# Gated cross-attention and mixture of experts on one core: the second step and the second tile table in another order

## Chip, cores and metric

The kernel runs on one core of a Trainium2 chip. The metric is the device time of one execution in microseconds (us). TensorE (PE) does matmuls and transposes, its weight loads are PEld; VectorE is DVE, ScalarE is ACT, GpSimd is POOL, and SP only issues DMAs and waits. The instructions of an engine start in program order. Between engines, and for a result that an engine reads back itself, order is kept by semaphores.

## The reference

```python
# x: 64 x 128 tokens x 128, ctx: 64 x 120 x 128, 8 experts, I = 256
x = x + tanh(g_xattn) * (softmax(LN(x) @ ctx.T / sqrt(128)) @ ctx @ W_out.T + b_out)
h = LN(x); n = LN(h) * ln_w + ln_b
logits = n @ router_w; e = argmax(logits); w = sigmoid(max(logits))
routed = (silu(n * w @ gate_w[e]) * (n * w @ up_w[e])) @ down_w[e]
shared = (silu(n @ sh_gate) * (n @ sh_up)) @ sh_down
x = x + tanh(g_ffn) * (h + routed + shared)
```

## The kernel before

**First phase.** The 64 sequences are 16 groups of four, two groups a pair, so 8 pairs. A loop of steps `c` works on three pairs at once: attention of pair `c-1` (its groups are `a` and `b`), the shared expert's first half of pair `c-2`, and routing plus the rest of pair `c-3`. Each engine has its own loop body with the same `c`, written by hand, so the order of the source is the order on the engine. Step 2 is the first with a shared expert: no routing yet, but the attention of groups 2 and 3, and the normalised rows of group 0 (`z_norm(0)`) that PE transposes (`z_transposes(0)`) and ACT copies to `xf_hi` and `xfT` (`copy_xf(0)`). DVE makes `xf_lo` from their difference (`xf_rest(0)`). PE then multiplies with the shared gate and up weights in two chunks (`shared_gate_up(0, 0)` and `(0, 1)`), ACT applies silu, DVE multiplies (`shared_hidden`). `keep_busy(n)` is `n` matmuls of 128 columns on constants whose result nobody reads.

In step 2 PE may transpose the context of group 3 only after `residual(1)` on DVE, which frees the bank; `residual(1)` comes at the end of step 1. The softmax of groups 2 and 3 on ACT waits for the maxima (`score_max`), and for `roots(2)`, which waits for `x_square(2)` on DVE; both ahead of the softmax in ACT's order, behind the silus.

**Routing.** Each token's row is scattered by POOL into a region of its expert in DRAM. `ranks` counts on PE, `choose` ahead of it on DVE gives the one-hot it needs.

**Second phase.** The rows are read back in 71 tiles of 128 tokens, two at a time: 36 tile pairs. Where a tile starts in DRAM and which expert it has stands in two tables that DVE computes with small operations: the first for tiles 0 to 23, in the last steps of the first phase, the second for tiles 24 to 70, within the first steps of the second phase. For each tile pair `c` of the loop PE does `z_transpose(c)`, `gate_and_up(c-1)`, `hidden_transposes(c-2)`, `down_products(c-3)`; DVE does `result(c-4)`, `xf_rest2(c)`, `routed_hidden(c-1)`, `hiddenT(c-2)`. `down_products(c-3)` waits for `result(c-4)`, which frees its bank. `experts_of_body` reads a word with the experts of eight tiles into registers of PE; for tile pairs 0, 4, 8, 12 and so on. SP loads the rows of a pair, up to eight ahead; those from pair 12 on wait for the second table (`s_rows`). POOL scatters the results to the output.

**The table's operations.** Each goes through `link`: it raises `s_tab` when done, and DVE waits for that right behind it. The parts are `tiles_counted`, `tiles_summed` (7 operations in the second table), `tiles_passed` (2 large ones), `tiles_placed` (3, and the signal to SP) and `tiles_experts` (5, and the signal to PE).

Of the kernel before, what the change touches and what calls it, by code (L numbers as in the profile page):

```python
# [25 lines left out]
def flamingo_kernel(nc, x, ctx_in, g_xattn, g_ffn, w_out, b_out, ln_w, ln_b, router_w,  # L26
# [35 lines left out]
    with ExitStack() as stack:  # L62
# [413 lines left out]
        def _(act):  # L476
# [237 lines left out]
        def _(dve):  # L714
# [231 lines left out]
            def early_rows():  # L946
                dve.wait_ge(s_free, EARLY_PAIR + 2)
                link(dve.tensor_copy(early_free[:, :], first_free[:, :]))

            def tiles_counted(t):  # L950

                steps, free = STEPS[t], early_free if t == 0 else first_free
                if t == 1:
                    dve.wait_ge(s_free, PAIRS + 1)
                link(dve.tensor_tensor(counts[:, :], free[:, :], region_at[:, :], ALU.subtract))
                link(dve.scalar_tensor_tensor(over[:, :, 0:steps],
                                              counts[:, :].rearrange("p (e a) -> p e a", a=1).to_broadcast([P, E, steps]),
                                              0.0 if t == 0 else float(P - 1),
                                              steps128[:, 0:steps].rearrange("p (a n) -> p a n", a=1).to_broadcast([P, E, steps]),
                                              ALU.add, ALU.is_ge))  # L960
                link(dve.tensor_reduce(n_tiles[:, :], over[:, :, 0:steps], AX_X, ALU.add))

            def tiles_summed(t):
                if t == 0:
                    link(dve.tensor_copy(cum[:, 0, E:2 * E], n_tiles[:, :]))
                else:
                    link(dve.tensor_tensor(cum[:, 0, E:2 * E], n_tiles[:, :], taken[:, :], ALU.subtract))
                for i, d in enumerate((1, 2, 4)):
                    link(dve.tensor_tensor(cum[:, i + 1, E:2 * E], cum[:, i, E:2 * E], cum[:, i, E - d:2 * E - d], ALU.add))
                if t == 0:  # L970
                    link(dve.tensor_scalar(cum[:, 3, E:2 * E], cum[:, 3, E:2 * E], float(EARLY), None, ALU.min))
                    link(dve.tensor_tensor(taken[:, :], cum[:, 3, E:2 * E], cum[:, 3, E - 1:2 * E - 1], ALU.subtract))
                    link(dve.tensor_tensor(skip[:, :], region_tile[:, :], cum[:, 3, E - 1:2 * E - 1], ALU.subtract))
                else:
                    link(dve.tensor_tensor(first_tile[:, :], region_tile[:, :], taken[:, :], ALU.add))
                    link(dve.tensor_tensor(skip[:, :], first_tile[:, :], cum[:, 3, E - 1:2 * E - 1], ALU.subtract))
                link(dve.tensor_tensor(skip_more[:, 0:E - 1], skip[:, 1:E], skip[:, 0:E - 1], ALU.subtract))

            def tiles_passed(t):
                n = COUNT[t]  # L980
                link(dve.tensor_tensor(past[:, 0:n], tile_no[:, 0:n].rearrange("p (t a) -> p t a", a=1).to_broadcast([P, n, E]),
                                       by_expert(cum[:, 3, E:2 * E], n), ALU.is_ge))
                link(dve.tensor_tensor(past_skip[:, 0:n], past[:, 0:n], by_expert(skip_more[:, :], n), ALU.mult))

            def tiles_placed(t):
                n, at = COUNT[t], FIRST[t]
                link(dve.tensor_reduce(tile_a[:, 0:n], past_skip[:, 0:n], AX_X, ALU.add))
                link(dve.scalar_tensor_tensor(tile_b[:, 0:n], tile_a[:, 0:n], skip[:, 0:1], tile_no[:, 0:n], ALU.add, ALU.add))
                link(dve.tensor_scalar(tile_row[:, at:at + n], tile_b[:, 0:n], float(P), float(E * REGION), ALU.mult, ALU.min))
                dve.engine_nop().then_inc(s_rows, 1)  # L990

            def tiles_experts(t):
                n, at = COUNT[t], FIRST[t] // BODY
                link(dve.tensor_reduce(tile_e[:, 0:n], past[:, 0:n], AX_X, ALU.add))
                link(dve.tensor_scalar(tile_a[:, 0:n], tile_e[:, 0:n], float(E - 1), None, ALU.min))
                link(dve.tensor_tensor(placed[:, 0:n // BODY, :], tile_a[:, 0:n].rearrange("p (w i) -> p w i", i=BODY),
                                       bit_place[:, :].rearrange("p (a i) -> p a i", a=1).to_broadcast([P, n // BODY, BODY]),
                                       ALU.mult))
                link(dve.tensor_reduce(body_experts_f[:, at:at + n // BODY], placed[:, 0:n // BODY, :], AX_X, ALU.add))
                link(dve.tensor_copy(body_experts[:, at:at + n // BODY], body_experts_f[:, at:at + n // BODY]))  # L1000
                dve.engine_nop().then_inc(s_table, 1)
# [35 lines left out]
            for c in range(1, PAIRS + 1):  # L1037
# [14 lines left out]
                if pair_live(routed):  # L1052
                    xf_rest(2 * routed)
                if pair_live(late):
                    top_logit(late)
                    hits(late)
                    hits_reversed(late)
                    first_hit(late)
                    choose(late)
                if pair_live(routed):  # L1060
                    shared_hidden(2 * routed, 0, attn)
                if c == 2:
                    score_max(a)
                    shared_hidden(2 * routed, 1, attn)
                if pair_live(c):
                    if c != 2:
                        x_stats(2 * c + 1)
# [10 lines left out]
                if c > 1:  # L1078
# [16 lines left out]
                if c == PAIRS:  # L1095
                    tiles_passed(0)
                    tiles_placed(0)
# [8 lines left out]
                row_scale(b)  # L1106
                z_root_square(attn)
# [3 lines left out]
                residual(b)  # L1111
# [98 lines left out]
        def _(pe):  # L1210
# [153 lines left out]
            for c in range(1, PAIRS + 1):  # L1364
# [5 lines left out]
                if pair_live(late):  # L1370
# [14 lines left out]
                if c == 2:  # L1385
                    shared_gate_up(0, 0, attn)
# [158 lines left out]
```

## Time and profile before

| | us |
|---|---|
| three runs, median | 309.34 (308.67 to 309.59) |
| profiled execution | 310.74 |
| its span, first to last instruction | 309.0 |
| PE busy | 284.8 (92% of the span) |
| DVE busy | 245.5 (79%) |
| ACT busy | 217.6 (70%) |
| POOL busy | 207.2 (67%) |
| mean granted clock of PE | 0.983 of full speed |

The profiled execution takes 1.74 us beyond its span, and 1.40 us more than the median. The first phase's steady steps run to about 165 us, the second phase from 188 us on. Line numbers are those of the kernel before.

### The profile page before, as it was taken

What the parts mean: (1) busy time and instruction counts of PE and PEld (TensorE: products, weight loads), DVE (VectorE), ACT (ScalarE), POOL (GpSimd) and SP (SyncE); (2) the same over time, 40 slices, a digit from 0 to 9 for tenths busy, and PEclk for the clock granted to TensorE, in tenths of its full rate; (3) what the DMA queues carried; (4) which work ended last, traced back from release to release, by engine and by line L of the source; (5) the groups of instructions that cost most, each with busy time, mean ns of one, the idle gap of its engine ahead of it and who ended that gap; (6) DMA issues with size and microseconds to landing.
All of it is one profiled execution on the core that took longest, in us unless ns stands there. A gap on an engine that the chain in (4) does not pass through costs nothing. (4 is left out here: it accounts for less than half of the span.)

```text
span 309.0 us, 7908 instructions
## 1 busy us (share of the span) xinstructions
PE 284.8 (92%) x2071; PEld 252.6 (82%) x2071; DVE 245.5 (79%) x913; ACT 217.6 (70%) x518; POOL 207.2 (67%) x316
## 2 busy tenths in 40 slices
PE   4888899999999999999899998998999999999960
PEld 4777798988989889889788797787988889889850
DVE  3667699799799898996999878988877778778750
ACT  3697887897898778978967985665575665665600
POOL 3242470687887987889875777637777665677773
PEclk9997999999999999999999999999999999999995
DMA  6999131062241252021122665534555444453110
GB/s 144 233 346 240 31 98 34 2 181 81 66 147 69 68 168 71 18 83 39 61 80 63 189 196 177 204 102 137 143 140 141 117 141 121 116 144 110 52 38 8
DMA packets 37451, 35.55 MB, mean 115 GB/s; under 512 B 4870, under 2 KB 33801, under 8 KB 37408
## 3 DMA queue, kind: packets, MB, share of 16 engines
q1 hardware_dynamic: 31776, 22.38, 28.5%
q0 software_dynamic: 5344, 12.66, 11.8%
q8 instruction: 19, 0.31, 0.4%
q14 instruction: 24, 0.20, 0.2%
q10 hardware_dynamic: 288, 0.00, 0.0%
HBM read 21.18 MB, written 14.30 MB: 115 GB/s over the span
## 5 line engine op out<-in xcount | busy, mean ns | idle before, releaser
L462 POOL DMA_INDIRECT out<-gate_up,res_token x71 | 71.1, 1002 | 33.7 <-issue 31.8
L418 POOL DMA_INDIRECT sorted_rows<-rows,pos x64 | 64.1, 1002 | 18.5 <-issue 18.1
L689 ACT ACTIVATE xf_hi<-bank,lnb,lnw 128x256 fp32r<-128x256 f32 (+1 forms) x36 | 20.3, 563 | 39.1 <-PE bank L1432 39.1
L1484 PE MATMUL bank<-down,probsT 128*128 x284 | 38.2, 277 | 1.8 <-DVE gate_up L1183 1.5
L1484 PEld LDWEIGHTS bank<-down,probsT 128*128 128x128 f32 x284 | 34.5, 192 | 3.2 <-issue 3.1
L702 ACT ACTIVATE act_s<-bank,srow 128x256 f32<-128x256 f32 x71 | 33.6, 474 | 3.3 <-PE bank L1457 2.8
L1166 DVE SCALAR_TENSOR_TENSOR n1T<-bank,srow,act_s 128x256 f32<-128x256 f32 x71 | 33.7, 482 | 1.9 <-ACT act_s L702 1.7
L406 POOL TENSOR_SCALAR rows<-x,base_scale,base_bias 128x128 f32<-128x128 f32 x56 | 28.6, 523 | 9.3 <-DVE base_bias L837 5.3
L385 POOL TENSOR_SCALAR n<-x_sb,root,x_bias 128x128 f32<-128x128 f32 x60 | 26.2, 460 | 12.3 <-DVE x_bias L755 12.3
L1457 PE MATMUL bank<-gate_up_lo,xf_hi 128*128 x71 | 31.2, 439 | 0.5 <-issue 0.5
L1344 PE MATMUL bank<-down,hid_s 128*128 128x128 f32 x256 | 31.6, 276 | 0.0
L1344 PEld LDWEIGHTS bank<-down,hid_s 128*128 128x128 f32 x256 | 30.1, 192 | 1.7 <-issue 1.5
L1150 DVE TENSOR_TENSOR xf_lo<-xfT,xf_hi 128x256 fp32r<-128x256 f32 (+1 forms) x36 | 15.2, 421 | 17.3 <-ACT xfT L691 16.7
L1457 PE MATMUL bank<-gate_up_hi,xf_hi 128*128 x71 | 28.1, 396 | 0.0
L1457 PE MATMUL bank<-gate_up_hi,xf_lo 128*128 x71 | 28.0, 395 | 0.0
L395 POOL TENSOR_SCALAR rows<-x,root,z_bias 128x128 f32<-128x128 f32 x28 | 12.5, 460 | 22.2 <-DVE z_bias L826 22.2
L524 ACT ACTIVATE act_s<-bank 128x512 f32<-128x512 f32 x32 | 18.0, 588 | 12.9 <-PE bank L1309 8.1
L1175 DVE COPY probsT<-bank 128x512 f32<-128x512 f32 (+1 forms) x36 | 24.2, 673 | 0.2 <-PE bank L1472 0.2
L853 DVE TENSOR_TENSOR hid_s<-bank,act_s 128x512 f32<-128x512 f32 x32 | 21.1, 680 | 2.4 <-ACT act_s L524 2.3
L1472 PEld LDWEIGHTS bank<-ident,n1T 128*128 128x128 f32 x142 | 17.6, 140 | 5.7 <-issue 0.5
L533 ACT ACTIVATE probs<-bank,neg_max 128x120 f32<-128x120 f32 x64 | 22.0, 366 | 0.0
L1472 PE MATMUL bank<-ident,n1T 128*128 128x128 f32 x142 | 21.5, 273 | 0.4 <-DVE probsT L1175 0.4
(157 smaller groups left out, 736.9 us busy)
## 6 DMA issues: line engine op xcount, KB each, us to landing
srow<-sorted_rows SPq DMA_DIRECT2D x71, 129.0 KB
x_sb<-in_x SPq DMA_DIRECT2D x16, 256.0 KB, 3.9
ctx_sb<-in_ctx SPq DMA_DIRECT2D x16, 240.0 KB, 4.1
sorted_rows<-filling SPq DMA_DIRECT2D x9, 129.0 KB
out<-gate_up,res_token POOLq DMA_INDIRECT x71
gate_up<-in_L_ffn_gate_w SPq DMA_DIRECT2D x1, 1024.0 KB, 8.4
gate_up<-in_L_ffn_up_w SPq DMA_DIRECT2D x1, 1024.0 KB, 10.9
sorted_rows<-rows,pos POOLq DMA_INDIRECT x64, 2.8
```

The source lines that it names most:

```text
L385: last = pool.tensor_scalar(n1[:, h, j, :], x_sb[:, g % X_RING, j, :], root[:, q % 2, t:t + 1], x_bias[:, q % 2, t:t + 1], ALU.mult, ALU.add)
L406: last = pool.tensor_scalar(rows[:, at + j, BASE:BASE + H], x1[:, slot, j, :], base_scale[:, slot, j:j + 1], base_bias[:, slot, j:j + 1], ...
L418: pool.indirect_dma_start(out=scratch, out_offset=bass.IndirectOffsetOnAxis(ap=pos[:, p % 2, t:t + 1], axis=0), in_=rows[:, GROUP * slot + ...
L462: pool.indirect_dma_start(out=out_rows, out_offset=bass.IndirectOffsetOnAxis(ap=res_token[:, n % RES_RING, i:i + 1], axis=0), in_=res[:, n ...
L533: last = act.activation(probs[:, h, j, 0:K], b_attn[g % 4][:, j * K:(j + 1) * K], ACT.Exp, bias=neg_max[:, h, j:j + 1], accum_out=probs[:, ...
L702: act.activation(act_r[:, i], b_gur[h][i][:, 0:I], ACT.Silu, scale=srow[:, slot, i, SCORE:SCORE + 1]).then_inc(t_act, 1)
L1166: dve.scalar_tensor_tensor(hid_r[:, h, i], b_gur[h][i][:, I:2 * I], srow[:, slot, i, SCORE:SCORE + 1], act_r[:, i], ALU.mult, ALU.mult).th ...
L1175: dve.tensor_copy(hidT_r[:, h, 0:tiles, :], b_hT[:, 0:tiles * I].rearrange("p (i m) -> p i m", i=tiles)).then_inc(t_hT, 1)
L1344: last = pe.matmul(zd_bank(g)[:, j * H:(j + 1) * H], hid_s[:, h, m, j * P:(j + 1) * P], down[:, E, m, :], start=(m == 0), stop=(m == CHUNK ...
L1457: last = pe.matmul(b_gur[h][i][:, :], xf[:, h, tile], w[:, bass.ds(experts[i], 1), :].rearrange("p a n -> p (a n)"), start=(k == 0), stop= ...
L1472: last = pe.transpose(b_hT[:, at:at + P], hid_r[:, h, i, m * P:(m + 1) * P], ident[:, :])
L1484: last = pe.matmul(b_dn2[:, i * H:(i + 1) * H], hidT_r[:, h, i, m * P:(m + 1) * P], down[:, bass.ds(experts[i], 1), m, :].rearrange("p a n ...
```

## The change

In step 2 PE does both scores ahead of `z_transposes(0)`, with eight constant matmuls ahead of the context of group 3 and eight more behind the transposes. ACT copies the context of group 3 ahead of `z_norm(0)`. DVE does both maxima and the moments ahead of the two `shared_hidden`, and in step 1 `residual(1)` ahead of the refinement of `z_root`. The word with the first experts is read ahead of `ranks(final)`. The table's wait moves from behind each operation to ahead of the next one of the table (`linked`), and the second table is spread.

```diff
@@ ACT
                 if c == 2:
                     copy_context(a)
+                    copy_context(b)
                     z_norm(0)
-                    copy_context(b)
                     copy_xf(0)
@@ DVE, tables
             def link(ins):
                 made[0] += 1
                 ins.then_inc(s_tab, 1)
+
+            def linked():
+
                 dve.wait_ge(s_tab, made[0])
@@ DVE, first phase
+                if c == 2:
+                    score_max(a)
+                    score_max(b)
+                    x_moments(2 * c)
+                    x_moments(2 * c + 1)
+                    x_square(c)
...
                 row_scale(b)
+                if c == 1:
+                    residual(b)
                 z_root_square(attn)
@@ DVE, second phase
             for c in range(1, TILE_PAIRS + 4):
                 if live2(c - 4):
                     result(c - 4)
+                if c == 4:
+                    tiles_added(1)
+                if c == 6:
+                    tiles_passed(1)
                 if live2(c):
                     xf_rest2(c)
                 if c == 1:
                     base(2 * final + 1)
+                if c == 3:
+                    tiles_left(1)
+                if c == 4:
+                    tiles_added(2)
                 if live2(c - 1):
                     routed_hidden(c - 1)
+                if c == 3:
+                    tiles_added(0)
+                if c == 5:
+                    tiles_skipped(1)
+                if c == 6:
+                    tiles_passed_skips(1)
                 if live2(c - 2):
                     hiddenT(c - 2)
-
-                if c == 3:
-                    tiles_summed(1)
-                if c == 5:
-                    tiles_passed(1)
-                if c == 6:
+                if c == 7:
                     tiles_placed(1)
-                if c == 7:
+                if c == 8:
                     tiles_experts(1)
@@ PE
+                if c == 2:
+                    keep_busy(8)
                 if c > 1:
                     context_transposes(b)
-                if c == 2:
-                    z_transposes(0)
...
                 if c == 2:
+                    z_transposes(0)
+                    keep_busy(8)
                     shared_gate_up(0, 0, attn)
...
-            ranks(final)
             pe.wait_ge(s_table, 1)
             words = {0: experts_of_body(0)}
+            ranks(final)
             z_transpose(1)
```

On PE, the head of step 2 before. `ctx_sb` is the context, `rows` the rows of group 0, `ctxT,n1T` the scores.

```order
L1231 MATMUL bank<-ident,ctx_sb 128x120 x8
L1282 MATMUL bank<-ident,rows 128x128 x4
L1242 MATMUL bank<-ctxT,n1T 128x120 x8
L1300 MATMUL bank<-xf_hi,gate_up_lo 128x512
L1301 MATMUL bank<-xf_hi,gate_up_hi 128x512
```

The same place in the changed kernel; `before,ones` are the constant matmuls.

```order
L1288 MATMUL bank<-ident,ctx_sb 128x120 x4
L1273 MATMUL bank<-before,ones 128x128 x8
L1288 MATMUL bank<-ident,ctx_sb 128x120 x4
L1299 MATMUL bank<-ctxT,n1T 128x120 x8
L1339 MATMUL bank<-ident,rows 128x128 x4
L1273 MATMUL bank<-before,ones 128x128 x8
L1357 MATMUL bank<-xf_hi,gate_up_lo 128x512
L1358 MATMUL bank<-xf_hi,gate_up_hi 128x512
```

The transposes of group 0 have moved behind the scores of groups 2 and 3.

On DVE, steps 3 and 4 of the second phase before. `cum`, `skip` and `first_tile` are the table; `gate_up<-bank,srow` is `result`, `xf_lo` is `xf_rest2`, `n1T` is `routed_hidden`, `probsT` is `hiddenT`.

```order
L1166 SCALAR_TENSOR_TENSOR n1T<-bank,srow,act_s 128x256 x2
L1175 COPY probsT<-bank 128x512
L967 TENSOR_TENSOR cum<-n_tiles,taken 128x8
L969 TENSOR_TENSOR cum<-cum 128x8 x3
L975 TENSOR_TENSOR first_tile<-region_tile,taken 128x8
L976 TENSOR_TENSOR skip<-first_tile,cum 128x8
L977 TENSOR_TENSOR skip_more<-skip 128x7
L1182 COPY res_token<-srow 128x2
L1183 TENSOR_TENSOR gate_up<-bank,srow 128x256
L1150 TENSOR_TENSOR xf_lo<-xfT,xf_hi 128x256
```

The same steps in the changed kernel.

```order
L982 TENSOR_TENSOR cum<-n_tiles,taken 128x8
L1214 SCALAR_TENSOR_TENSOR n1T<-bank,srow,act_s 128x256 x2
L987 TENSOR_TENSOR cum<-cum 128x8
L1223 COPY probsT<-bank 128x512
L1230 COPY res_token<-srow 128x2
L1231 TENSOR_TENSOR gate_up<-bank,srow 128x256
L987 TENSOR_TENSOR cum<-cum 128x8
L1198 TENSOR_TENSOR xf_lo<-xfT,xf_hi 128x256
L987 TENSOR_TENSOR cum<-cum 128x8
```

Between `hiddenT` and the next `result` stands nothing of the table any more; the last three operations (`first_tile`, `skip`, `skip_more`) have moved to step 5, ahead of `hiddenT`.

## Rows read from the trace of the kernel before

**Rows 1.** Windows, PE: stretch in us, its length, busy (instructions), granted clock, DMA share, GB/s.
```profile
45.00:165.00 120.00, 117.92 (x916) 1.00 0.25 77
188.00:299.00 111.00, 108.53 (x720) 1.00 0.43 126
```
**Rows 2.** Windows, PE, within step 2: same columns.
```profile
26.00:27.00 1.00, 1.00 (x7) 0.50 1.12 216
34.00:36.00 2.00, 0.58 (x6) 1.00 0.00 0
```
**Rows 3.** Timeline of step 2: start, length in us, engine, line, operation [idle before <-releaser].
```profile
22.57 0.16 DVE L805 TENSOR_TENSOR z_root<-z_root 128x4 f32<-128x4 f32 x1 [0.47 <-ACT z_root L569]
23.25 1.13 DVE L778 SCALAR_TENSOR_TENSOR x<-bank,row_inv,x_sb 128x128 f32<-128x128 f32 x4
23.43 1.64 ACT L577 ACTIVATE rows<-x,z_bias,z_root 128x128 f32<-128x128 f32 x4
24.52 0.60 PE L1231 MATMUL bank<-ident,ctx_sb 120*128 120x120 f32 x4 [1.66 <-DVE x L778]
25.13 1.02 PE L1282 MATMUL bank<-ident,rows 128*128 128x128 f32 x4
25.16 0.57 ACT L507 ACTIVATE ctxT<-bank 128x480 f32<-128x480 f32 x1
25.94 3.25 PE L1242 MATMUL bank<-ctxT,n1T 128*128 128x120 f32 x16
26.86 0.77 ACT L517 ACTIVATE xfT<-bank,lnb,lnw 128x512 f32<-128x512 f32 x1
28.10 0.67 DVE L844 TENSOR_TENSOR xf_lo<-xfT,xf_hi 128x512 fp32r<-128x512 f32 x1
29.96 0.63 PE L1304 MATMUL bank<-xf_lo,gate_up_hi 128*128 128x512 f32 x2
33.67 0.21 ACT L561 ACTIVATE ln_sq<-sq 128x12 f32<-128x12 f32 x1 [0.44 <-DVE sq L732]
35.54 0.70 PE L1262 MATMUL bank<-ident,probs 128*121 128x128 f32 x4 [1.42 <-ACT probs L533]
```
**Rows 4.** Timeline at the start of the second phase.
```profile
188.23 0.41 PE L1432 MATMUL bank<-ident,srow 128*128 128x128 f32 x2 [0.68 <-issue]
188.69 0.69 DVE L853 TENSOR_TENSOR hid_s<-bank,act_s 128x512 f32<-128x512 f32 x1
190.05 1.95 PE L1344 MATMUL bank<-down,hid_s 128*128 128x128 f32 x16
```
**Rows 5.** Windows, DVE, cut at the starts of `gate_and_up` 3, 5, 6, 7 and 17.
```profile
197.10:201.13 4.03, 3.79 (x16) 1.00 0.49 167
204.08:207.39 3.31, 3.24 (x9) 1.00 0.31 88
207.39:210.69 3.30, 3.19 (x10) 1.00 0.49 141
210.69:214.84 4.15, 3.97 (x14) 1.00 0.39 115
241.40:244.36 2.96, 2.33 (x7) 1.00 0.44 131
```
**Rows 6.** Timeline in steps 4, 5 and 18 of the second phase.
```profile
197.37 0.16 DVE L967 TENSOR_TENSOR cum<-n_tiles,taken 128x8 f32<-128x8 f32 x1
198.77 0.17 DVE L1182 COPY res_token<-srow 128x2 int32<-128x2 int32 x1
199.51 1.15 PE L1484 MATMUL bank<-down,probsT 128*128 x8 [0.30 <-DVE gate_up L1183]
201.14 0.50 PE L1457 MATMUL bank<-gate_up_lo,xf_hi 128*128 x1 [0.26 <-issue]
242.76 0.43 DVE L1150 TENSOR_TENSOR xf_lo<-xfT,xf_hi 128x256 fp32r<-128x256 f32 x1 [0.62 <-ACT xfT L691]
```
**Rows 7.** Line L990, the signal that the tables' rows are there: length, first and last start.
```profile
L990 DVEq ENGINE_NOP  x2: 14/14/14, 165.8 to 208.8; - x2
```

More of the change, by code:

```diff
@@ L947, in early_rows @@
                 dve.wait_ge(s_free, EARLY_PAIR + 2)
+                linked()
                 link(dve.tensor_copy(early_free[:, :], first_free[:, :]))
@@ L954, in tiles_counted @@
                     dve.wait_ge(s_free, PAIRS + 1)
+                linked()
                 link(dve.tensor_tensor(counts[:, :], free[:, :], region_at[:, :], ALU.subtract))
+                linked()
                 link(dve.scalar_tensor_tensor(over[:, :, 0:steps],
@@ L960, in tiles_counted, with tiles_left, tiles_added, tiles_skipped @@
                                               ALU.add, ALU.is_ge))
+                linked()
                 link(dve.tensor_reduce(n_tiles[:, :], over[:, :, 0:steps], AX_X, ALU.add))
             def tiles_summed(t):
+                tiles_left(t)
+                for i in range(3):
+                    tiles_added(i)
+                tiles_skipped(t)
+            def tiles_left(t):
                 if t == 0:
+                    linked()
                     link(dve.tensor_copy(cum[:, 0, E:2 * E], n_tiles[:, :]))
                 else:
+                    linked()
                     link(dve.tensor_tensor(cum[:, 0, E:2 * E], n_tiles[:, :], taken[:, :], ALU.subtract))
-                for i, d in enumerate((1, 2, 4)):
-                    link(dve.tensor_tensor(cum[:, i + 1, E:2 * E], cum[:, i, E:2 * E], cum[:, i, E - d:2 * E - d], ALU.add))
+            def tiles_added(i):
+                d = 1 << i
+                linked()
+                link(dve.tensor_tensor(cum[:, i + 1, E:2 * E], cum[:, i, E:2 * E], cum[:, i, E - d:2 * E - d], ALU.add))
+            def tiles_skipped(t):
                 if t == 0:
+                    linked()
                     link(dve.tensor_scalar(cum[:, 3, E:2 * E], cum[:, 3, E:2 * E], float(EARLY), None, ALU.min))
+                    linked()
                     link(dve.tensor_tensor(taken[:, :], cum[:, 3, E:2 * E], cum[:, 3, E - 1:2 * E - 1], ALU.subtract))
+                    linked()
                     link(dve.tensor_tensor(skip[:, :], region_tile[:, :], cum[:, 3, E - 1:2 * E - 1], ALU.subtract))
                 else:
+                    linked()
                     link(dve.tensor_tensor(first_tile[:, :], region_tile[:, :], taken[:, :], ALU.add))
+                    linked()
                     link(dve.tensor_tensor(skip[:, :], first_tile[:, :], cum[:, 3, E - 1:2 * E - 1], ALU.subtract))
+                linked()
                 link(dve.tensor_tensor(skip_more[:, 0:E - 1], skip[:, 1:E], skip[:, 0:E - 1], ALU.subtract))
@@ L980, in tiles_passed, with tiles_passed_skips @@
                 n = COUNT[t]
+                linked()
                 link(dve.tensor_tensor(past[:, 0:n], tile_no[:, 0:n].rearrange("p (t a) -> p t a", a=1).to_broadcast([P, n, E]),
                                        by_expert(cum[:, 3, E:2 * E], n), ALU.is_ge))
+            def tiles_passed_skips(t):
+                n = COUNT[t]
+                linked()
                 link(dve.tensor_tensor(past_skip[:, 0:n], past[:, 0:n], by_expert(skip_more[:, :], n), ALU.mult))
@@ L993, in tiles_experts @@
                 n, at = COUNT[t], FIRST[t] // BODY
+                linked()
                 link(dve.tensor_reduce(tile_e[:, 0:n], past[:, 0:n], AX_X, ALU.add))
+                linked()
                 link(dve.tensor_scalar(tile_a[:, 0:n], tile_e[:, 0:n], float(E - 1), None, ALU.min))
+                linked()
                 link(dve.tensor_tensor(placed[:, 0:n // BODY, :], tile_a[:, 0:n].rearrange("p (w i) -> p w i", i=BODY),
@@ L998, in tiles_experts @@
                                        ALU.mult))
+                linked()
                 link(dve.tensor_reduce(body_experts_f[:, at:at + n // BODY], placed[:, 0:n // BODY, :], AX_X, ALU.add))
+                linked()
                 link(dve.tensor_copy(body_experts[:, at:at + n // BODY], body_experts_f[:, at:at + n // BODY]))
+                linked()
                 dve.engine_nop().then_inc(s_table, 1)
@@ L1077, in _ @@
                     score_max(a)
-                if c > 1:
                     score_max(b)
@@ L1096, in _ @@
                     tiles_passed(0)
+                    tiles_passed_skips(0)
                     tiles_placed(0)
@@ L1110, in _ @@
                 z_scalars(a)
-                residual(b)
+                if c > 1:
+                    residual(b)
                 base_scalars(a)
```

10 lines of the change are left out of this document (6 added, 4 removed).

## The prediction

> **What bounds the kernel now.** I read the windows first. In the steady part of the first phase PE is busy 117.92 of 120 us, in the second phase 108.53 of 111 [rows 1]. PE sets the pace of both, so a faster DVE or ACT gives nothing there, and what can be won lies where PE waits or runs at a lower clock. The windows of step 2 show both: between 26 and 27 us the granted clock is 0.50, that is 1.2 instead of 2.4 GHz, and between 34 and 36 us PE is busy for only 0.58 of 2 us [rows 2]. Then the timeline of step 2 tells who waits for whom [rows 3], and the windows of the second phase, cut at the starts of `gate_and_up`, show that a tile pair takes 2.96 us when undisturbed, but 4.03, 3.31, 3.30 and 4.15 us where the second table is made [rows 5]. The last place is the start of the second phase, where PE stands idle for 0.68 us ahead of a transpose, released by nothing but its own queue [rows 4]: there it reads the word with the experts. The change touches these three places. Since PE is the bound before and behind each, a gain made there shifts all that follows.
>
> **Term 1, step 2.** Before: DVE was free at 22.57 - 0.47 = 22.10 but waited for ACT's root, did four small operations, and began `residual(1)` at 23.25. It took 1.13 us, and PE's context transposes, idle for 1.66 us, began at 24.52. `z_transposes(0)` at 25.13 and the 16 passes of both scores from 25.94 ran at half clock: 1.02 and 3.25 us. They ended at 29.19, gate and up came behind them, and the products with `xf_lo` began at 29.96 [rows 3].
>
> After, step by step. `residual(1)` runs from 22.10 to 23.23, the four small operations take 23.25 - 22.57 = 0.68 us behind it, so `z_bias` is ready at about 23.95, 0.6 us later than before. The context transposes begin at about 23.4 and take 0.60; ACT copies them in 0.57, until 24.6, then does `z_norm(0)` in 1.64, until about 26.2. Meanwhile PE does the scores. At the full clock their 16 passes take about 2.0 us, estimated as 3.25 less what the half clock added: of 3.25 us some 2.5 were at half, 3.25 - 1.25 = 2.0. They fit between 24.0 and 26.1, ahead of `z_transposes(0)`, which now costs at the full clock about 1.02 - 0.4 = 0.6 us and ends at 26.8. The two copies by ACT follow back to back; they ended 27.63 - 26.15 = 1.48 us behind the transposes and so end at 28.3. `xf_lo` (0.67) no longer waits for DVE's statistics, ends at 29.0, and PE's products with it begin at 29.05 instead of 29.96: 0.91 earlier. From there silu, the table load and the roots follow on ACT as before, and one more wait goes: ACT waited 0.44 us for `sq`, since the moments stood behind both `shared_hidden`; now they are done at about 31.1, before ACT's table load has ended. Hence the softmax, and PE's transposes of it that waited for it until 35.54, come 0.91 + 0.44 = 1.35 us earlier. What becomes late is `shared_hidden(0, 0)`, moved behind two maxima and the moments, by some 0.2 us; PE's second `values` waits for `shared_hidden(0, 1)`, but still has the softmax's wait of 1.42 us behind it as cover. The 16 constant matmuls stand in gaps of PE and cost nothing as long as `xf_hi` and the context come later than their end (about 0.6 us each group, ending at 23.4 and 27.4, against 23.4 and 27.6). I take 1.3 us. Bounds: 1.6 if the gaps close entirely; -0.2 if the half clock falls on gate and up instead, whose time from 27.6 to 30.6 it would double in part (1.5 us, what 3 us at half cost before, against 1.3 won).
>
> The row shows: PE idle for 1.66 us, and then the clock falls, while after the 1.42 us idle ahead of 35.54 it stays at 1.00 between 34 and 36 us [rows 2, 3]. The Trainium skill ("TensorE: Matmul & The Clock Gate", Part 1, the HAM clock gate) says that the gate judges by recent activity in a free-running window, so the same gap can be punished in one run and not in another. By that rule the filler makes the fall less likely, not impossible; it is a rival below, and its chance there is taken from the two gaps of this trace.
>
> **Term 2, the word of experts.** PE's gap of 0.68 us [rows 4] goes: the word is now read while PE still works on shared gate and up and then waits for the one-hot of `ranks`, and the first table has been ready since long before. So the transposes begin about 0.7 us earlier. But behind `gate_and_up(0)` stands `shared_down`, which waits for DVE's `hid_s`, and that ends at 188.69 + 0.69 = 189.38 whatever PE does; `shared_down` began at 190.05 - 0.23 (its weights load ahead) = 189.82. It can begin at 189.45, so 0.35 us are won, and the rest becomes a wait for DVE. Bounds: 0 (the read delays `ranks`, and with it the whole chain on DVE) and 0.68.
>
> **Term 3, the second table.** Four stretches before: 4.03 + 3.31 + 3.30 + 4.15 = 14.79 us against 4 x 2.96 = 11.84, an excess of 2.95 us [rows 5]. How it comes about shows in step 4: the seven sums run from 197.37 to 198.77, 1.40 us between `hiddenT` and the next `result`, and `down_products` waits for that `result` (0.30 by the row, 0.56 against the steady place) [rows 6]. So this place bears 1.40 - 0.56 = 0.84 us for nothing. The stall then uncovers the read of the next word: 4.03 - 2.96 = 1.07, 0.51 more than the stall, seen as PE's idle of 0.26 before 201.14 and the weights' load before it. The word of tile pair 12 and later ones are read inside undisturbed steps, at no cost.
>
> After, with DVE's idle of 0.62 us a step ahead of `xf_lo` [rows 6] and the 0.84 us in front of `result`:
> - Steps 3 and 4: two and two small operations, each of some 0.1 to 0.2 us and none between `hiddenT` and `result` but one behind it. No stall, and the read in step 5 is covered: 1.07 won.
> - Step 5: three dependent ones at 0.20 us, 0.6 ahead of `hiddenT`: under 0.84, no stall.
> - Step 6: the two large ones, 0.6 us each, one partly in the idle of 0.62. DVE comes out about 1.0 late: a stall of 0.2 where 0.35 was.
> - Step 7 and 8: the blocks `tiles_placed` and `tiles_experts` stand as before, one step later. They cost 0.34 (3.30 - 2.96) and 1.19 (4.15 - 2.96, with a word). The word of step 9 now follows the first block; where it is uncovered (0.5), it also gives the second block's `result` as much room, so the sum of both stays at 1.0 to 1.5; I count 1.05.
>
> That leaves an excess of 0.2 + 1.05 = 1.25, and 2.95 - 1.25 = 1.7 us won. A check by DVE's work: the four stretches hold 3.79 + 3.24 + 3.19 + 3.97 - 4 x 2.33 = 4.87 us of table; six steps offer 6 x 0.62 = 3.72 of idle and once 0.84. At least 0.3 us of excess stays, so 2.65 is the upper bound. The lower is 0.9: only the 1.07 of steps 3 to 5, less 0.2 of new stalls. The moved waits (`linked`) alone give about 0.03 us at each block's end; in the first table PE is the bound and hides it.
>
> **Sum.** 1.3 + 0.35 + 1.7 = 3.35 us. The profiled execution takes 310.74 (span 309.0), so it would become 307.4; the median of the runs is 1.40 us lower, 309.34, and becomes 306.0.
>
> **The rivals.**
> - A: as reckoned, 2.4 to 4.4 us won, 305.0 to 306.9. For it: each of the three waits is seen in a row, and PE is the bound on both sides. Chance 0.62.
> - B: the clock falls again within step 2, on gate and up, for about 3 us. It costs 1.5: 306.0 + 1.5 = 307.5. For it: it fell at this place before. Against: PE's gaps shrink from 1.66 to at most 0.5 us, and a gap of 1.42 went unpunished. Chance 0.12.
> - C: the table's operations now stand ahead of what PE waits for (`xf_lo`, `n1T`, `probsT`), stall steps 4 to 7 a little each and keep uncovering the words: term 3 gives 0.5 instead of 1.7: 307.2. For it: DVE is busy for 2.33 of 2.96 us in a steady step. Chance 0.14.
> - D: little or nothing won, within 0.9 us: the won time is given back at a transfer or at POOL, whose stores are not moved by terms 2 and 3: 308.9. Against: POOL has idle time later in the phase. Chance 0.07.
> - E: slower. The second table's rows reach SP a step later. Before, the signal came at 208.8 [rows 7], and pair 12 was transposed 3 x 2.96 - 0.2 = 8.7 us behind 214.84, at 223.5: 14.7 us of room. After, the signal comes one step (about 3.3 us) later in the program, so about 11 us are left. If issue and landing of pair 12 take longer than that, PE stands for the rest; from 11 + 3.35 = 14.4 us on the kernel is slower, at 16 us it takes 309.34 + 1.6 = 310.9. Against: the load also waits for `result(4)`, as before, which comes at about the same moment, and a steady pair needs its rows within less than eight steps. Chance 0.05.
>
> **How the numbers follow.** Time 306.0, that of A. Terms at their lower bounds sum to -0.2 + 0 + 0.9 = 0.7, at their upper ones to 1.6 + 0.68 + 2.65 = 4.9. All six at once is unlikely, so the range is 304.8 (4.5 won) to 308.2 (1.1 won); it holds A, B, C. A difference of 0.3%, 0.93 us, is about what a measurement of this kernel can tell. Faster by more: A, B and C, 0.88. Within: D, 0.07. Slower: E, 0.05.
>
> **What would show it.** Right: granted clock 1.00 from 14 us to the end of step 2; context transposes at about 23.4; the softmax transposes at about 34.2; no idle before the first `gate_and_up` and a wait for `hid_s` before `shared_down`; stretches of 2.96 us from `gate_and_up` 3 to 5, and of some 3.3 and 3.9 only in steps 8 and 9. Wrong: a clock of 0.50 anywhere in step 2 (B); PE waits for `xf_lo` or `n1T` in steps 4 to 7 (C); PE waits for `srow` at pair 12 (E); softmax transposes later than 35.

## The result and the profile after

| | before | after |
|---|---|---|
| median of the runs, us | 309.46 (308.67 to 311.05, 4 runs) | 306.5 (305.72 to 307.25, 4 runs) |
| profiled execution | 310.74 | 306.82 |
| its span | 309.0 | 305.1 |
| mean granted clock in it | 0.983 | 0.989 |

The ratio is 0.9908, 95% interval 0.9881 to 0.9936. Two later runs of the same kernel gave 0.9888 (0.9856 to 0.992) and 0.9902 (0.9871 to 0.9934). The median of 306.5 stands 0.5 us above the 306.0 forecast. But two of the terms that make up the forecast were sized wrongly, and the experiments below are about them.

Windows of the kernel after; columns are stretch, length, then busy time and instructions of PE, PEld, DVE, ACT and POOL, the granted clock, DMA share, GB/s:

```profile
26.00:27.00 1.00, 0.68 (x6) 0.50 (x6) 0.93 (x8) 0.68 (x2) 0.96 (x3) 1.00 1.08 257
34.00:36.00 2.00, 1.08 (x9) 1.08 (x10) 0.80 (x6) 2.00 (x14) 1.52 (x4) 1.00 0.06 12
45.00:165.00 120.00, 118.51 (x927) 107.89 (x927) 107.87 (x455) 100.39 (x258) 90.81 (x153) 1.00 0.25 77
186.00:297.00 111.00, 108.72 (x731) 95.07 (x727) 89.72 (x244) 65.86 (x142) 77.81 (x78) 1.00 0.44 127
```

PE is still the bound in both phases, as in [rows 1]. In step 2 the clock stands at 1.00 where [rows 2] had 0.50. Timeline of step 2 after, for [rows 3]:

```profile
22.47 0.17 DVE L768 RECIPROCAL row_inv<-probs 128x4 f32<-128x4 f32 x1
23.94 0.60 PE L1288 MATMUL bank<-ident,ctx_sb 120*128 120x120 f32 x4
24.38 2.04 PE L1299 MATMUL bank<-ctxT,n1T 128*128 128x120 f32 x16
26.74 0.66 PE L1339 MATMUL bank<-ident,rows 128*128 128x128 f32 x4 [0.32 <-ACT rows L577]
28.35 0.47 PE L1357 MATMUL bank<-xf_hi,gate_up_lo 128*128 128x512 f32 x1 [0.51 <-ACT xf_hi L516]
28.91 0.69 DVE L844 TENSOR_TENSOR xf_lo<-xfT,xf_hi 128x512 fp32r<-128x512 f32 x1 [0.65 <-ACT xfT L517]
29.66 0.73 PE L1361 MATMUL bank<-xf_lo,gate_up_hi 128*128 128x512 f32 x2
33.04 0.21 ACT L561 ACTIVATE ln_sq<-sq 128x12 f32<-128x12 f32 x1
34.92 0.70 PE L1319 MATMUL bank<-ident,probs 128*121 128x128 f32 x4 [0.98 <-ACT probs L533]
```

The scores stand ahead of the transposes of `rows` and take 2.04 us instead of 3.25. ACT no longer waits for `sq`. The softmax transposes begin at 34.92 instead of 35.54, in an execution that entered step 2 later (`row_inv` at 22.47 instead of 21.93). Start of the second phase, for [rows 4]:

```profile
185.75 0.21 PE L1382 MATMUL bank<-onehot,before 128*128 128x72 bf16 x1 [0.71 <-DVE onehot L893]
186.01 0.42 PE L1491 MATMUL bank<-ident,srow 128*128 128x128 f32 x2
187.29 0.69 DVE L853 TENSOR_TENSOR hid_s<-bank,act_s 128x512 f32<-128x512 f32 x1
188.04 1.16 PE L1401 MATMUL bank<-down,hid_s 128*128 128x128 f32 x8
```

The idle time of 0.68 us before the transposes is gone, and `shared_down` follows `hid_s`. But PE now waits 0.71 us for `onehot`; experiment 4 is about that. Windows, DVE, cut at the starts of `gate_and_up` 3 and 4, then 6 to 9, and two steady ones, for [rows 5]:

```profile
195.24:198.19 2.95, 2.48 (x9) 1.00 0.60 204
204.10:207.05 2.95, 2.91 (x8) 1.00 0.46 135
207.05:210.75 3.70, 3.59 (x11) 1.00 0.52 133
210.75:213.88 3.13, 2.95 (x11) 1.00 0.52 145
237.50:240.46 2.96, 2.33 (x7) 1.00 0.57 172
```

From 195.24 to 213.88 six stretches take 18.64 us, 0.91 more than 6 x 2.955. The first four are undisturbed. The stall sits where `tiles_placed` and `tiles_experts` stand, and there the read of the word still shows, with the 0.24 us that [rows 6] had as 0.26:

```profile
210.75 0.49 PE L1516 MATMUL bank<-gate_up_lo,xf_hi 128*128 x1 [0.24 <-issue]
```

Where the 3.9 us between the two spans went, by the same instruction in both traces: -0.54 at the start of the kernel, +1.16 in step 2, +0.30 in steps 3 to 7, +0.89 in the step with the first table, -0.40 at `base` near 183 us, +0.51 at the word, +2.03 in the second table; the sum is 3.95. The start and steps 3 to 7 vary in this way between executions of kernels that are alike there: over all 14 traces `row_inv` of step 2 comes between 21.59 and 22.87 us, and the stretch from step 3 to 7 differs by 0.65.

**Two groups of runs.** Each run lists the mean clock granted over its whole span. Of 60 further runs of the kernel before, in the three batches of experiments, 35 lie at 0.987 or more and 25 below. Within a batch the medians of these groups were 308.82 and 309.95, 309.16 and 310.37, 308.91 and 309.90: the low clock goes with 1.0 to 1.2 us. Below, "high" and "low" are these groups. The line at 0.987 was drawn after the runs, and some lie close to it. The profiled execution of before was a low one. In the 14 traces the clock falls within step 2 in two (before, waits_only), at 151 to 156 us in five (all with an edit), and in neither place in seven; no trace has both.

### The profile page after: what moved, and what is told of

It reads as the page before. It is cut to its first block and busy times, and to the rows that moved or that the text cites. A ratio compares the mean times of both kernels' runs of the same rounds, so it can differ in the third digit from the quotient of the medians.

```text
span 305.1 us, 7937 instructions
## 1 busy us (share of the span) xinstructions
PE 284.7 (93%) x2087; PEld 253.2 (83%) x2087; DVE 243.7 (80%) x913; ACT 217.5 (71%) x518; POOL 206.9 (68%) x316
```

## The experiments

### 1. One part alone, on the kernel before

**step2_only**: the new order of steps 1 and 2 on three engines, with the constant matmuls.

```diff
@@ PE, step 2
+                if c == 2:
+                    keep_busy(8)
                 if c > 1:
                     context_transposes(b)
-                if c == 2:
-                    z_transposes(0)
...
+                    z_transposes(0)
+                    keep_busy(8)
@@ ACT, step 2
                     copy_context(a)
+                    copy_context(b)
                     z_norm(0)
-                    copy_context(b)
```

> The kernel before with only the orders of steps 1 and 2 changed on PE, ACT and DVE (and the 16 constant matmuls). Theory M (the gain is the sum of three local waits removed; the other differences between the two profiles vary from one execution to the next): the softmax transposes of step 2 about 1.2 us earlier against the start of step 2, granted clock 1.00 throughout, second phase as before; time 1.2 us lower, ratio 0.996. Rival W (the moved waits of the first table give the 0.9 us that the last step of the first phase gained): same for this kernel, and no gain between 140 and 165 us; under M a gain or loss there of up to 0.5 us may show by chance. Rival K (the clock alone is the gain of step 2): also 1.2 us; told apart by the kernel without fillers.

Measured: 308.98 us median (12 runs), ratio 0.9993 (0.9977 to 1.0009). High 308.84 (9 runs), beside 308.82 of before: nothing won in runs of like clock. In its trace it takes 12.44 us from `row_inv` to the softmax transposes. Windows of step2_only:

```profile
22.00:34.00 12.00, 10.14 (x76) 8.21 (x73) 10.17 (x49) 10.27 (x25) 2.29 (x5) 1.00 0.84 196
150.00:153.00 3.00, 2.46 (x17) 2.19 (x15) 2.93 (x6) 2.61 (x5) 2.64 (x3) 0.86 0.34 123
153.00:156.00 3.00, 3.00 (x14) 2.65 (x13) 2.46 (x10) 1.73 (x3) 2.59 (x5) 0.57 0.04 12
```

The clock no longer falls in step 2, and in this execution, a low one, it falls at 151 to 156 us instead.

**word_only**: the word read ahead of `ranks(final)`.

```diff
-            ranks(final)
             pe.wait_ge(s_table, 1)
             words = {0: experts_of_body(0)}
+            ranks(final)
```

> The kernel before with only the first word of experts read ahead of the last ranks. M: PE's idle of 0.68 us ahead of the transposes goes, shared_down begins about 0.4 to 0.5 us earlier against the ranks, set by DVE's hid_s; time 0.5 us lower, ratio 0.9985, within what can be measured. Rival: the gap only moves in front of shared_down: 0.0 us.

Measured: 308.80 (12 runs), ratio 1.0001 (0.9976 to 1.0026); high 308.52 (7 runs), 0.30 below before. Its trace is the most telling one for term 1, since its step 2 is that of the kernel before, word for word. Windows, then timeline of word_only:

```profile
22.00:34.00 12.00, 8.83 (x59) 7.01 (x57) 10.10 (x49) 10.16 (x25) 2.26 (x5) 1.00 0.82 202
```
```profile
21.74 0.17 DVE L768 RECIPROCAL row_inv<-probs 128x4 f32<-128x4 f32 x1
24.32 0.60 PE L1231 MATMUL bank<-ident,ctx_sb 120*128 120x120 f32 x4 [1.66 <-DVE x L778]
34.31 0.70 PE L1262 MATMUL bank<-ident,probs 128*121 128x128 f32 x4 [1.42 <-ACT probs L533]
```

The same idle time of 1.66 us stands ahead of the context transposes, and the clock stays at 1.00. From `row_inv` to the softmax transposes it takes 12.57 us; in the profiled execution of before it took 13.61 (21.93 to 35.54), and with the new order it takes 12.45 (22.47 to 34.92). The other traces agree: 12.57 and 12.59 in the two further ones with the old order and the clock up (before_filler, spread_only), 13.61 in waits_only, where it fell, and 12.44 to 12.46 in all nine with the new order.

**spread_only**: the second table spread over the steps, but each wait still right behind its operation.

```diff
             def link(ins):
                 made[0] += 1
                 ins.then_inc(s_tab, 1)
+                dve.wait_ge(s_tab, made[0])
             def linked():
-                dve.wait_ge(s_tab, made[0])
+                return
```
(against the changed kernel; step 2 and the word as before)

> The kernel before with the second table spread as in the changed kernel, but with DVE's wait still behind each table operation. M: tile pairs 2 to 9 take 2.96 us each save the last two with about 3.3 and 3.6: about 2.0 us less than before, ratio 0.9935. W: each table operation put between those of the tiles stops DVE for its own latency, some 0.1 us each: the gain falls to about 1.0 us, and new stalls in steps 5 to 7.

Measured: 308.11 (9 runs), ratio 0.9952 (0.9929 to 0.9975); high 307.11 (5 runs), 1.71 below before. Of the four parts this one alone has a ratio whose interval leaves out 1. Its trace has the clock at 1.00 through step 2, again with the order of before, and a fall at 151 to 156 us:

```profile
22.00:34.00 12.00, 8.76 (x58) 6.94 (x56) 10.16 (x49) 10.15 (x24) 2.31 (x5) 1.00 0.76 185
151.00:154.00 3.00, 2.45 (x10) 1.94 (x10) 2.90 (x7) 1.82 (x4) 2.64 (x5) 0.74 0.24 88
```

**waits_only**: only the waits moved, nothing spread.

```diff
             def link(ins):
                 made[0] += 1
                 ins.then_inc(s_tab, 1)
+            def linked():
                 dve.wait_ge(s_tab, made[0])
...
+                linked()
                 link(dve.tensor_reduce(n_tiles[:, :], over[:, :, 0:steps], AX_X, ALU.add))
```

> The kernel before with only the table's wait moved from behind each operation to ahead of the next one; both tables where they were. M: 0.03 to 0.1 us at each block's end, most of it hidden behind PE: time 0.1 to 0.3 us lower, ratio 0.9995. W: the last step of the first phase, which holds the first table, comes 0.9 us shorter, ratio 0.997.

Measured: 309.52 (12 runs), ratio 0.9998 (0.9978 to 1.0018); high 308.58 (6 runs, from 308.08 to 310.44), 0.24 below before, which that spread doesn't tell from nothing. Six of twelve runs are low; the profiled one is, and its clock fell in step 2:

```profile
22.00:34.00 12.00, 10.26 (x61) 8.97 (x60) 9.06 (x44) 9.60 (x18) 2.50 (x5) 0.86 0.85 202
```

What the moved waits save is seen at the end of a block, in the traces of before and of the changed kernel, where `hid_s` stands behind `n_tiles` and does not need it:

```profile
152.55 0.49 DVE L961 TENSOR_REDUCE n_tiles<-over 128x8 f32<-128x320 f32 x1
153.07 1.29 DVE L853 TENSOR_TENSOR hid_s<-bank,act_s 128x512 f32<-128x512 f32 x2
```
```profile
151.09 0.49 DVE L968 TENSOR_REDUCE n_tiles<-over 128x8 f32<-128x320 f32 x1
151.49 1.28 DVE L853 TENSOR_TENSOR hid_s<-bank,act_s 128x512 f32<-128x512 f32 x2
```

The step from one to the other is 0.52 before and 0.40 after: 0.12 us at this block end. PE's wait for that `hid_s` is 0.47 before and 0.28 after.

### 2. The clock and the constant matmuls

**after_again**: the changed kernel, unchanged, beside those below.

> The changed kernel again, for its runs apart by their mean granted clock (0.988 or more, or 0.985 or less), as the runs of the first four experiments fall into two groups 1.15 us apart. Theory C (step 2's new order won 1.3 us in the profile only because the granted clock fell there in the profiled execution of before, and does not in others; with the clock up it is worth 0.1): runs with the high clock at 306.2 to 306.5, that is 2.4 to 2.6 below the same runs of before, made of 1.7 (table), 0.3 (word), 0.3 (waits). Rival A (the prediction's step 2): 3.5 below those of before.

Measured: 306.28 (306.18 to 306.74, 6 runs), all high, 2.88 below the high group of before (309.16).

**after_no_filler**: the changed kernel without both `keep_busy(8)`.

```diff
-                if c == 2:
-                    keep_busy(8)
...
                     z_transposes(0)
-                    keep_busy(8)
```

> The changed kernel without its 16 constant matmuls in step 2. Theory C: runs with the high clock take as long as those of the changed kernel (within 0.2 us), since the fillers stand in gaps; PE has a gap of about 0.5 to 1.0 us before the context of group 3, short of the 1.66 of before, so the clock falls in step 2 rarely, and the share of runs with the low clock is about that of the changed kernel. Rival F (the fillers alone keep the clock): it falls in step 2 in the profile, 1.2 us lost, and most runs are of the low group.

Measured: 306.82 (6 runs), ratio 0.9893 (0.986 to 0.9927); high 306.47 (4 runs), 0.19 above after_again. The clock stayed at 1.00 in step 2 without them, with PE busy for 9.20 of 12 us, and fell at 151 us. So the matmuls are not what held the clock in this execution:

```profile
22.00:34.00 12.00, 9.20 (x59) 7.17 (x57) 10.17 (x49) 10.29 (x26) 2.35 (x5) 1.00 0.91 207
150.00:153.00 3.00, 2.73 (x16) 2.17 (x15) 2.91 (x7) 2.37 (x5) 2.64 (x4) 0.81 0.33 120
```

**before_filler**: the kernel before with constant matmuls in the gap of 1.66 us and no other edit.

```diff
+                if c == 2:
+                    keep_busy(20)
                 if c > 1:
                     context_transposes(b)
```

> The kernel before with 20 constant matmuls (about 1.5 us) in PE's gap of step 2 ahead of the context of group 3, and nothing else. Theory C: granted clock 1.00 in step 2, softmax transposes 12.5 us behind the second row_scale of step 1 as in the kernels whose clock stayed up, and no gain in the runs with the high clock (308.8). Rival A: with the clock up the old order still loses some 0.9 us against the changed one in step 2.

Measured: 309.24 (11 runs), ratio 0.9986 (0.9966 to 1.0007); high 309.14 (9 runs), beside 309.16. In its trace the clock is 1.00 through step 2 and the softmax transposes come 12.57 us behind `row_inv`, as in word_only without these matmuls. Two of 11 runs are low, against 7 of 17 of before in the same batch. That points to fewer falls, but the numbers are too small to show it, and the high group wins nothing.

### 3. The rest of the second table spread as well

**spread_all**: the changed kernel, with `tiles_passed_skips` a step later, the three operations of `tiles_placed` apart in step 8, and the five of `tiles_experts` in steps 9 to 11, each behind another large operation.

```diff
+                if c == 7:
+                    tiles_passed_skips(1)
+                if c == 8:
+                    placed_part(0)
+                if c == 9:
+                    experts_part(0)
...
-                if c == 7:
-                    tiles_placed(1)
-                if c == 8:
-                    tiles_experts(1)
```

> The changed kernel with the rest of the second table spread too: the second large product in step 7, the row numbers in step 8, the experts in steps 9 to 11, each in the idle time ahead of xf_lo or next to the silus. The profile of the changed kernel has 0.27 and 0.67 us of excess left in the tile pairs of steps 8 and 9. Theory: these go, all pairs take 2.95 us, 0.9 us less in every group of runs, ratio to before 0.988. Rival: the later table delays the rows of pair 12 (signal about 3 us later): PE waits at step 12 and the time rises.

Measured: 306.45 (6 runs), ratio 0.9892 (0.9855 to 0.993). Its trace has the six stretches from `gate_and_up` 3 to 9 at 2.94 to 2.97 us. The median is 0.17 above that of after_again; only two of the six runs are high (306.02), 0.26 below it, so what it is worth stayed open until experiment 4.

### 4. Why PE waits 0.71 us for `onehot`

The traces of before and after differ by 0.4 us on DVE at one place that no step of the prediction names. Timeline of DVE in the changed kernel:

```profile
182.56 0.22 DVE L1040 CAST body_experts<-body_experts_f 128x3 int32<-128x3 f32 x1
183.25 0.69 DVE L863 TENSOR_TENSOR rows<-bank,rows 128x512 f32<-128x512 f32 x1 [0.47 <-DVE body_experts L1040]
```

In the kernel before the same pair follows with a gap of 0.11 us (184.37 + 0.17, then 184.65). What `base` needs had been there in both: in the changed kernel its operands from PE ended at about 181.2, and ACT's rows at 182.44; in the kernel before ACT's rows ended at 184.23. The gap is 0.46 or 0.47 in every trace with `linked` so far (after, after_again, after_no_filler, spread_all, waits_only) and 0.11 to 0.12 in the five without. Yet the instructions next to it and their waits are the same in both kernels. So either the moved waits act here in some way (L), or they only shifted DVE's instruction stream by a few instructions, and a pause that belongs to a place in the stream fell between these two (P). Empty instructions at DVE's start tell them apart, since they shift the stream and touch nothing else:

```diff
+            for _ in range(7):
+                dve.engine_nop()
             dve.wait_ge(s_const, CONSTS)
```

**after_third** is the changed kernel again, **after_nop3** and **after_nop7** have 3 and 7 of them, **spread_all_nop7** is spread_all with 7.

> The changed kernel once more, beside the two kernels below. Both theories: 306.3 us median within 0.4. In the trace VectorE's `base` (L863) at 183 us stands 0.47 us behind `body_experts`, and TensorE waits 0.7 us for `onehot` behind it; in the kernel before these were about 0.1 and 0.3.

> The changed kernel with 3 empty instructions at the start of VectorE's program, where VectorE waits for constants anyway. Theory P (the 0.47 us ahead of `base` belongs to a place in VectorE's instruction stream, which the moved waits shifted by a few instructions): the 0.47 us moves to an operation a few instructions later in the program's order of the table, that is ahead of `tile_a`, `placed`, `body_experts_f` or `body_experts`, and `base` follows its cast by 0.1. Theory L (it comes of the wait that now stands where it stands): unchanged, 0.47 ahead of `base`.

> The changed kernel with 7 empty instructions at the start of VectorE's program. Theory P: the 0.47 us falls into VectorE's idle time ahead of `xf_lo` (1.23 us), `base` follows `body_experts` by 0.1, TensorE waits about 0.3 instead of 0.7 us for `onehot`, and the median is about 0.4 us below after_third: 305.9. Theory L: gap and time as in after_third, 306.3.

> spread_all (the whole second table spread one by one, to step 11) with the same 7 empty instructions: the best version if both hold. Theory P: all tile pairs of the second phase at 2.95 us, 0.9 us below after_third in the second phase and 0.4 us at `base`: 305.0 median. If what is won in the second phase is given back at its end, as the runs of spread_all left open: 305.6 to 305.9. Theory L: 305.4 to 306.0.

| | runs | median, us | ratio (95%) | high group |
|---|---|---|---|---|
| before | 11 | 309.36 | | 308.91 (6) |
| after_third | 6 | 305.96 | 0.9902 (0.9871 to 0.9934) | 305.95 (5) |
| after_nop3 | 1 | 307.25 | | none |
| after_nop7 | 6 | 305.54 | 0.9883 (0.9857 to 0.9908) | 305.52 (5) |
| spread_all_nop7 | 6 | 304.61 | 0.9867 (0.9831 to 0.9903) | 304.56 (4) |

Timeline of DVE and PE in after_nop7:

```profile
181.37 0.23 DVE L1040 CAST body_experts<-body_experts_f 128x3 int32<-128x3 f32 x1
181.71 0.69 DVE L863 TENSOR_TENSOR rows<-bank,rows 128x512 f32<-128x512 f32 x1
184.22 0.21 PE L1384 MATMUL bank<-onehot,before 128*128 128x72 bf16 x1 [0.35 <-DVE onehot L893]
```

The pause is gone (0.11 us), PE's wait for `onehot` falls from 0.77 in after_third to 0.35, and the median falls by 0.42, in the high group by 0.43. The runs of the two kernels overlap (305.72 to 308.21 and 305.28 to 306.81), so the times agree with a gain of 0.4 but don't show it by themselves; the traces show it at its place, where `base` comes 0.39 us earlier behind the same instruction of an earlier step. L is refuted: the waits stand exactly as they did, and the pause is gone. Of P is shown that the number of instructions ahead decides whether the pause stands here. That it belongs to a fixed place in the stream, and moves with it, is not shown: with three empty instructions it was to appear among the table's small operations, and it is already gone there. What makes it, no row names, and it stays open.

```profile
183.42 0.17 DVE L1040 CAST body_experts<-body_experts_f 128x3 int32<-128x3 f32 x1
183.70 0.69 DVE L863 TENSOR_TENSOR rows<-bank,rows 128x512 f32<-128x512 f32 x1
```

The four operations ahead of this cast follow each other without a pause as well. Where it went isn't visible, possibly under DVE's idle time of 1.22 us ahead of `xf_lo`. The only run of after_nop3 is a low one and says nothing of the time.

spread_all_nop7 has the 0.9 us of spread_all too. Windows, DVE, from `gate_and_up` 6 to 9:

```profile
202.71:205.66 2.95, 2.91 (x8) 1.00 0.54 149
205.66:208.61 2.95, 2.69 (x10) 1.00 0.42 126
208.61:211.57 2.96, 2.96 (x8) 1.00 0.35 98
```

DVE is as good as full in the third of them, and PE loses nothing. In the high group it stands 0.96 us below after_nop7 (304.45 to 304.63 in four runs, 305.28 to 306.02 in five), which answers the question that spread_all left open: the 0.9 us are not given back. At 304.61 it is the best version: 1.35 us below after_third and 4.75 below the kernel before in the same batch (medians).

## Why the prediction was right, and where it was not

**The bound.** Right. PE sets the pace on both sides of all three places, and what was won at each is still there in the last instruction: the shift of 3.93 us after step 10 of the second phase is still 3.91 at the end of the span.

**Term 1, step 2: the step that failed.** Within the profiled executions it came as predicted: clock 1.00, context transposes at 23.94 (23.4 forecast, and this execution is 0.54 late at `row_inv`), no wait for `sq`, and step 2 shorter by 13.61 - 12.45 = 1.16 us where I took 1.3. But the 1.3 us were reckoned from an execution in which the clock had fallen, and the sum then carried them over to the median of the runs; 35 of the 60 further runs of before are in the high group, without such a fall. With the clock up, the order of before takes 12.57 us (word_only) and the new one 12.45: 0.12 us. step2_only confirms it with 0.0 in the high group. Of the 1.3 us, the clock's part is the 1.04 between the two traces with the old order (13.61 and 12.57), and it is had only in the executions in which the clock would have fallen. The idle time of 1.66 us that goes returns in part as PE's waits for `rows` (0.32) and `xf_hi` (0.51).

**The clock as a rival.** I gave 0.12 to a fall on gate and up within step 2. No trace with the new order showed one there. But five traces (step2_only, spread_only, after_no_filler, spread_all, after_nop3) showed one between 151 and 156 us, in the step with the first table, where PE waits for DVE's `hid_s` (0.54 us in step2_only, 0.27 in after_no_filler). That place the prediction did not look at. A fall there costs 1.3 to 1.5 us by the stage table below. The Trainium skill ("TensorE: Matmul & The Clock Gate", Part 1, the HAM clock gate) says that the gate goes by how busy PE has been recently, and that its window runs free of the kernel. From that I infer that the same gap can be punished in one execution and not in another. The traces agree: with one and the same step 2, the clock fell in before and in waits_only, and did not in word_only and spread_only. What I left out is the conclusion for the sum: a term that comes of such a fall must be weighted with how often it happens. The changed kernel was low in 2 of 16 runs, the kernel before in 25 of 60; at 1.1 us each that is an estimated 0.3 us of the mean. Whether the share fell through the change isn't settled, since kernels with the same step 2 and more spreading (spread_all, spread_all_nop7) were low in 6 of 12. All kernels with the new order of step 2 together were low in 15 of 53 runs, those with the old one and no filler in 40 of 93.

**Term 2, the word.** 0.35 forecast, 0.51 in the trace, 0.30 in word_only's high group: right within its bounds; the stage table below has 0.4 to 0.6. `shared_down` does wait for `hid_s`, as reckoned (187.29 + 0.69 = 187.98, start 188.04).

**Term 3, the second table.** 1.7 forecast. spread_only has 1.71 in its high group; in the change's trace it is 2.03, with the waits moved too. Steps 3 to 5 came out without a stall, as reckoned, and so did step 6, where I had charged 0.2. The two blocks cost 0.91, where I had 1.05, though in the other order: 3.70 first, with the word in it, then 3.13.

**The moved waits: the second step that failed.** 0.03 us a block end forecast, 0.12 measured, and I had called them hidden in the first table because PE is the bound there. It is not in that step: DVE is busy for 2.9 of 3 us and PE waits for `hid_s`. The stage with the first table is 0.4 to 0.9 us shorter in the traces with the moved waits, where I had put nothing. The pause at `base` took about 0.35 back, and no term had it.

**The sum.** In the high groups: 0.0 + 0.30 + 1.71 + 0.24 = 2.25 for the four parts alone, and 2.88 and 2.96 for all together. The high groups of before alone lie 0.34 apart between batches, so groups of 5 to 9 runs can't settle a rest of 0.7. The traces can, for the most part, since they have each stage by itself. The table holds the time in us between the starts of two instructions, in every trace whose clock did not fall in that stage:

| stage | old form | new form | saved |
|---|---|---|---|
| step 2: `row_inv` to softmax transposes | 12.57 to 12.59 (3 traces) | 12.44 to 12.46 (9) | 0.1 |
| first table, waits moved: `onehot` near 134 to `onehot` near 176 | 41.92 to 42.31 (3) | 41.42 to 41.54 (6) | 0.4 to 0.9 |
| from there to `base` near 184 | 8.13 to 8.34 (8) | 8.49 to 8.59 (6) | -0.15 to -0.46 |
| the word: `base` to `gate_and_up` 3 | 12.43 to 12.56 (5) | 11.98 to 12.00 (9) | 0.4 to 0.6 |
| second table: `gate_and_up` 3 to 9 | 20.69 to 21.19 (4) | 18.64 to 18.65 (6) | 2.0 to 2.5 |

In the row of `base`, the new form is that with the pause of 0.47, and the old one includes the kernels with empty instructions. In the last row, the new form is that of the changed kernel; spread_only has 18.83 there, waits_only 20.38, and spread_all 17.73. With a fall of the clock the second row reads 43.52 and 43.62 in the old form and 42.76 to 42.94 in the new one.

By the means of these rows the change saves 0.13 + 0.62 - 0.35 + 0.53 + 2.22 = 3.15 us when the clock is up, 0.2 to 0.3 above the high groups of the runs. So the forecast of 3.35 came out near by luck in part. Term 1 had 1.2 us too much. The word had 0.2 too little, the second table 0.5, the first table 0.6, and the pause was missing. The median of 309.34 from which I subtracted is itself above the high groups of before (308.8 to 309.2); the clocks of its three runs are not on record.

**The rivals.** C is refuted: no PE wait for `xf_lo` or `n1T` in steps 4 to 7, and six traces of the change's second table agree within 0.01 us. D is refuted by the last instruction. E is refuted: the transpose of pair 12 begins in step with its neighbours, with no wait for `srow`.

## What to carry to other kernels

A profile is one execution. Before a term is carried to the median, ask whether what it removes is there in every execution: compare the mean clock in the runs' list with that of the profiled one, and take the length of the stretch from a trace in which the clock stayed up. Where a serial chain of small operations fills an engine, put its links singly into the steps, behind large operations and away from the one that the bound waits for; doing so to the last link (spread_all) gave a further 0.9 us. After any edit that changes how many instructions an engine has, look for a new pause with no late operand in the stretch behind it; here three or seven empty instructions at the start took one of 0.35 us off the critical path.

## What the runs showed of the hardware

The granted clock falls from 1.00 to 0.50 of full speed (2.4 to 1.2 GHz) in some executions of a kernel and not in others: in one trace (before) behind an idle time of 1.66 us, in another (word_only) not behind the same 1.66. The low runs of before are 1.0 to 1.2 us slower in the median.

DVE paused for 0.46 or 0.47 us between two instructions whose operands were there, in all six traces of kernels with the moved waits and no empty instructions, and for 0.11 us once 3 or 7 of them stood ahead. With seven instructions that do nothing the stretch that ends in `base` is 0.39 us shorter than in after_third, and the median is 0.42 us lower, within runs that overlap.

A wait of DVE on its own last operation, placed right behind it, delays an independent next one: 0.52 us from start to start with it, 0.40 without (before, after). The second table's serial chain cost 2.96 to 3.46 us of stall as four blocks (before, word_only, step2_only, before_filler), 0.91 with its first half spread (after), and none with its second half spread as well (spread_all).
